# Per-head scores over 32 rows, in interleaved head pairs, in a two-layer decoder kernel

**Trace summary.** How to read it: one execution, slowest core, us unless ns; L and a number is a source line. 1 busy time by engine, 2 the same in 40 slices (tenths; PEclk the granted TensorE clock), 3 DMA queues, 4 the chain that set the end, 5 groups by cost and what they waited for, 6 DMA issues and landing times.

```text
span 5139.0 us, 57903 instructions
## 1 busy us (share of the span) xinstructions
PE 3701.0 (72%) x19488; PEld 2588.0 (50%) x19488; DVE 2670.1 (52%) x5885; ACT 1755.8 (34%) x3107; POOL 824.4 (16%) x1045
## 2 busy tenths in 40 slices
PE   5368577586867768587686867768587686867768
PEld 5246364454645446364454646446364454636445
DVE  0363654646556464654646455464654646455464
ACT  1134333243423334243243424324242333424324
POOL 1110211112021111212102021111212111021111
PEclk9579788797878879788797878879788787978879
DMA  4200000000000000000000000000000000000000
GB/s 139 66 1 5 11 5 11 1 10 6 5 11 5 11 1 5 11 5 11 3 14 1 5 11 5 11 1 5 11 5 11 5 11 1 5 11 5 5 1 5
DMA packets 58455, 58.42 MB, mean 11 GB/s; under 512 B 11937, under 2 KB 54593, under 8 KB 58081
## 3 DMA queue, kind: packets, MB, share of 16 engines
q1 hardware_dynamic: 55906, 45.13, 2.9%
q0 software_dynamic: 2176, 8.39, 0.5%
HBM read 40.91 MB, written 12.59 MB: 10 GB/s over the span
## 4 chain that ended last, share of the span: by engine, by line
issue 58%; PE 15%; DVE 13%; POOL 9%; ACT 1%; POOLq 0%; DVEq 0%; DMA 0%; SPq 0%
PE PS L1005 5%; POOL rstd L725 3%; DVE arena L1562 3%; POOL arena L805 2%; POOL arena L765 2%; POOL XB L729 2%; PE PS L1096 1%; DVE X L1390 1%; PE PS L1202 1%; PE PS L1175 1%; PE PS L1046 1%; PE PS L1108 1%; DVE arena L1559 1%; DVE arena L1589 1%; DVE arena L1573 1%
## 5 line engine op out<-in xcount | busy, mean ns | idle before, releaser
L725 POOL TENSOR_TENSOR rstd<-rstd,mhalf 128x2 f32<-128x2 f32 x224 | 170.9, 763 | 2880.6 <-DVE rstd L1385 2880.6
L1653 DVE TENSOR_REDUCE arena<-PS 128x2 f32<-128x512 f32 x512 | 354.9, 693 | 386.8 <-PE PS L1283 386.8
L1005 PE MATMUL PS<-arena 128*32 128x256 f32 x2048 | 528.6, 385 | 4.2 <-ACT arena L972 3.9
L972 ACT ACTIVATE arena<-PS 128x512 f32<-128x512 f32 x512 | 304.1, 597 | 511.4 <-PE PS L1302 510.3
L1271 PE MATMUL PS<-arena,place 128*97 128x256 bf16 x3072 | 377.3, 272 | 0.0
L1271 PEld LDWEIGHTS PS<-arena,place 128*97 128x97 bf16 x3072 | 339.6, 124 | 5.2
L828 ACT ACTIVATE xT<-PS 128x512 f32<-128x512 f32 x160 | 95.7, 598 | 707.0 <-PE PS L999 707.0
L1005 PEld LDWEIGHTS PS<-arena 128*32 128x32 f32 x2048 | 183.0, 109 | 223.2 <-issue 95.5
L1449 DVE SCALAR_TENSOR_TENSOR arena<-PS,arena 128x384 f32<-128x384 f32 x256 | 142.8, 558 | 279.1 <-PE PS L1097 277.2
L1301 PE MATMUL PS<-arena 97*128 97x256 bf16 x1024 | 255.4, 275 | 22.9 <-ACT arena L980 22.9
L1005 PE MATMUL PS<-xT,inW 128*128 128x256 f32 x1024 | 255.2, 416 | 0.0
(11 more groups left out here) (271 smaller groups left out, 7822.9 us busy)
## 6 DMA issues: line engine op xcount, KB each, us to landing
xall<-in_x POOLq DMA_DIRECT2D x8, 1024.0 KB, 6.4
xin<-in_x SPq DMA_DIRECT2D x32, 256.0 KB
cin<-in_ctx SPq DMA_DIRECT2D x32, 256.0 KB
out_dram<-Y SPq DMA_DIRECT2D x32, 256.0 KB, 2.2
keys_d<-keysS SPq DMA_DIRECT2D x1, 2048.0 KB
vals_d<-valsT SPq DMA_DIRECT2D x32, 64.0 KB
keys<-keys_d SPq DMA_DIRECT2D x32, 64.0 KB
vals<-vals_d SPq DMA_DIRECT2D x32, 64.0 KB
```

What stands on the lines that cost most here:

```text
L725: G.tensor_tensor(rstd[s][:], rstd[s][:], mhalf[:, 0:TB], ALU.pow).then_inc(ln_rstd, 1)
L972: A.activation(PT[s][h % 2], bank(s, h % 2).rearrange("p (t n) -> p t n", t=TB), ACT.Exp, scale=XD ** -0.5).then_inc(pt_made, 1)
L1005: last = T.matmul(dst, lhs(k), rhs(k), start=(k == 0), stop=(k == n - 1))
L1653: V.tensor_reduce(MX[s][:, :, h], bank(s, h % 4).rearrange("p (t n) -> p t n", t=TB), axis=AX.X, op=MAX, negate=True).then_inc(mx_made, 1)
```

**Old kernel.**

| what | before |
|---|---|
| median of three runs | 5141.58 us |
| span of the profiled execution | 5139.0 us |
| TensorE matmul busy | 3701.0 us (72%) |
| VectorE busy | 2670.1 us (52%) |
| ScalarE busy | 1755.8 us (34%) |
| GpSimd busy | 824.4 us (16%) |
| granted TensorE clock, mean of the span | 0.828 |
| score stage of one turn, 1180.30 to 1209.7 us | 29.4 us |
| granted clock, 1180.30 to 1182.30 us | 0.50 |
| granted clock, 1184.50 to 1209.70 us | 1.00 |

**Computes.**

```python
qh = q.reshape(Bq, Sq, nh, dh).transpose(0, 2, 1, 3)      # nh = 8, dh = 32
kh = k.reshape(Bq, Sq, nh, dh).transpose(0, 2, 1, 3)      # k = v = context
vh = v.reshape(Bq, Sq, nh, dh).transpose(0, 2, 1, 3)
...
D = jnp.exp(log_D - max_log_D)                            # decay of the gates, causal
qk = jnp.einsum('bhsd,bhtd->bhst', qh, kh) / jnp.sqrt(jnp.float32(dh))
C = qk * D
normalizer = jnp.maximum(jnp.abs(C.sum(-1, keepdims=True)), jnp.exp(-max_log_D))
h = jnp.einsum('bhst,bhtd->bhsd', C / (normalizer + EPS), vh)
```

**Change tried.** The copies cTh, the constant they were made with and their semaphore are gone. A head's scores contract over its own 32 rows of cT and xT. Heads go in pairs: the matmuls of the two heads alternate, for the scores and for the values, and a pair starts once both of its products are there.

```diff
-                for s in PAIR:
-                    once(g, c_kept, i, s)
-                    for kc in range(KC):
-                        last = G.tensor_tensor(cTh[s][:, MC * kc:MC * (kc + 1), :], cT[s][:, kc, :].unsqueeze(1)
-                                               .broadcast_to([P, MC, S]), headrows[:].unsqueeze(2)
-                                               .broadcast_to([P, MC, S]), MUL)
-                    last.then_inc(ch_made, 1)
...
-                    def scores(h):
-                        kc = h // MC
-                        if h >= 2:
-                            nth(pe, cc_made, i, MH * SLOTS, MH * s + h - 1)
-                        T.matmul(bank(s, h % 2)[:, 0:S], cTh[s][:, h, 0:P], xT[s][:, kc, :], start=True, stop=True)
-                        T.matmul(bank(s, h % 2)[:, S:S + P], cTh[s][:, h, P:S], xT[s][:, kc, P:S],
-                                 start=True, stop=True).then_inc(qk_made, 1)
+                    def scores(p):
+                        for u in range(2):
+                            h = 2 * p + u
+                            if h >= 2:
+                                nth(pe, cc_made, i, MH * SLOTS, MH * s + h - 1)
+                            rows = slice(MD * (h % MC), MD * (h % MC + 1))
+                            T.matmul(bank(s, u)[:, 0:S], cT[s][rows, h // MC, 0:P], xT[s][rows, h // MC, :],
+                                     start=True, stop=True)
+                        for u in range(2):
+                            h = 2 * p + u
+                            rows = slice(MD * (h % MC), MD * (h % MC + 1))
+                            T.matmul(bank(s, u)[:, S:S + P], cT[s][rows, h // MC, P:S], xT[s][rows, h // MC, P:S],
+                                     start=True, stop=True).then_inc(qk_made, 1)
...
                     scores(0)
-                    scores(1)
...
-                    for h in range(MH):
-                        nth(pe, cc_made, i, MH * SLOTS, MH * s + h + 1)
-
-                        dst = bank(s, 2, 2)[2 * MD * (h % 2):2 * MD * (h % 2 + 1), S * (h // 2):S * (h // 2 + 1)]
-                        T.matmul(dst, VA[s][:, 0, h, :], CC[s][:, h, 0:S], start=True, stop=False)
-                        last = T.matmul(dst[:, P:S], VA[s][:, 1, h, :], CC[s][:, h, S:S + P], start=False, stop=True)
-                        if h + 2 < MH:
-                            scores(h + 2)
-                        if s == 0 and h in (1, 3):
-                            cast(1, 2 + h // 2)
-                        if s == 1 and h == 1:
+                    for p in range(MH // 2):
+                        nth(pe, cc_made, i, MH * SLOTS, MH * s + 2 * p + 2)
+                        dst = [bank(s, 2, 2)[2 * MD * u:2 * MD * (u + 1), S * p:S * (p + 1)] for u in range(2)]
+                        for u in range(2):
+                            T.matmul(dst[u], VA[s][:, 0, 2 * p + u, :], CC[s][:, 2 * p + u, 0:S], start=True, stop=False)
+                        for u in range(2):
+                            last = T.matmul(dst[u][:, P:S], VA[s][:, 1, 2 * p + u, :], CC[s][:, 2 * p + u, S:S + P],
+                                            start=False, stop=True)
+                        if p + 1 < MH // 2:
+                            scores(p + 1)
+                        if s == 0 and p < 2:
+                            cast(1, 2 + p)
+                        if s == 1 and p == 0:
                             turn_values(0)
```

More of the change, by code:

```diff
@@ L89, in constants @@
     return {"c_ident": ident, "c_pool": pool.reshape(P, -1), "c_amask": amask.reshape(P, -1),
-            "c_headrows": np.kron(np.eye(MC), np.ones((MD, 1))).astype(f), "c_maxput": maxput, "c_maskrow": maskrow,
+            "c_maxput": maxput, "c_maskrow": maskrow,
             "c_dec": np.hstack([decu, decc]).astype(f),
@@ L123, in build @@
         maskrow = sb("maskrow", [P, 1])
-        headrows = sb("headrows", [P, MC])
         onesrow = sb("onesrow", [1, P])
@@ L266, in _ @@
                 load(maskrow[:], a["c_maskrow"])
-                load(headrows[:], a["c_headrows"])
                 load(dec[:], a["c_dec"])
@@ L507, in build @@
         cT = pair("cT", [P, KC, S])
-        cTh = pair("cTh", [P, MH, S])
         X = pair("X", [P, TB, D])
@@ L635, in build @@
         rm_split, vm_made, hsq_made, sum_read = sems("rm_split", "vm_made", "hsq_made", "sum_read")
-        ch_made, pv_kept, pv_turned = sems("ch_made", "pv_kept", "pv_turned")
+        pv_kept, pv_turned = sems("pv_kept", "pv_turned")
         zeros_set = sem("zeros_set")
@@ L1089, in _ @@
                     once(pe, em_made, i, s)
-                    once(pe, ch_made, i, s)
-                    def scores(h):
-                        kc = h // MC
-                        if h >= 2:
-                            nth(pe, cc_made, i, MH * SLOTS, MH * s + h - 1)
-                        T.matmul(bank(s, h % 2)[:, 0:S], cTh[s][:, h, 0:P], xT[s][:, kc, :], start=True, stop=True)
-                        T.matmul(bank(s, h % 2)[:, S:S + P], cTh[s][:, h, P:S], xT[s][:, kc, P:S],
-                                 start=True, stop=True).then_inc(qk_made, 1)
+                    def scores(p):
[11 more added lines that the diff above has]
+                                     start=True, stop=True).then_inc(qk_made, 1)
```

**Forecast.** The prediction took the score stage as bound by TensorE and the first norm's scalings as on the path. Gains of 2.4 us each made 4.8 a turn, times 16 is 77, so 5065 us, 8 in 10 between 5000 and 5140.

**Effect.** The edit cost 1.1% of the run time.

The changed kernel takes 5198.73 us (median of four runs, 5194.43 to 5199.15) against 5142.39 us before. The ratio is 1.0108, with a 95% interval of 1.0094 to 1.0122: slower by 56 us, or 3.5 us in each of the 16 turns.

The account below looks back on a forecast made before the run.

Parts of the forecast that it names:

- the half clock at the start makes the first pair dearer: Score stage: half clock makes only the first pair dearer; a pair takes 3.1 us, the stage 27 us, 2.4 less.
- The rival: Score stage: TensorE idle over a third of each pair keeps clock 0.50; kernel near 5195 us; chance of slower 0.14.
- The first norm: First layer norm: without GpSimd's copies beside them, VectorE's scalings of X fall from 3.87 to 1.5 us, returning 2.4 per turn.
- The overlaps: Score stage: a pair's score matmuls overlap, 0.75 us instead of 1.3 to 1.5; its value matmuls likely too, another 0.75.
- the overlap of the values: Score stage: value matmuls on two column halves likely overlap; if not, each of eight pairs costs 0.6 us more.

**Why the prediction was wrong, and where it was right.**

**The main cause.** Contracting the scores over 32 rows keeps TensorE at its half clock for the whole score stage, and at half clock the stage takes 34.7 us instead of 28.9. The granted clock there was 1.00 before the change, after the first 4 us, and 0.50 from end to end with it, in all 16 turns of the trace. Two single edits show which part does it: the 32 rows alone, in the old order of heads, took 5412.1 us with TensorE 97% busy at 0.50; the pairs alone, over 128 rows with the copies kept, took 5133.9 us at 1.00. Two kinds of filler show it again: the same added matmuls gave 5081.1 us over 128 rows (clock 0.97 after two pairs) and 5233.7 us over 32 rows (clock 0.50). The two runs that stayed at 0.50, the 32 rows alone and the fillers over 32 rows, did so in 14 of 16 turns each. In the other two the clock rose late in the stage, right behind its eight transposes over 128 rows. Nonzero weights in the rows are not what counts: in the zeroed copies 96 of the 128 rows of each score's stationary operand were zeros, and the clock rose all the same. What the runs leave open is whether the number of rows itself counts or the way the array is set for row groups; only 32 of 128 rows was tried.

The four combinations, in us:

| | heads one by one | heads in pairs |
|---|---|---|
| scores over 128 rows, copies kept | 5142 (before) | 5134 |
| scores over 32 rows, copies dropped | 5412 | 5199 (the change) |

Neither part shows its worth alone. At half clock the pairs save 213 us, as the overlaps there take four half-speed matmuls off each head pair; over 128 rows, with most of the stage at full clock, only 8 us.

**The step that failed: "the half clock at the start makes the first pair dearer", and no more than the first.** The forecast put the score stage at 27 us by pricing all later pairs at the full clock that the kernel before shows from 1184.5 us on. That clock belonged to the full-row matmuls which the change replaces. Measured was 34.7 us, 4.23 us a pair instead of the 3.1 in the forecast. With the clock brought back by fillers over 128 rows a pair took 2.83 us, so the work of a pair was priced well and the clock was not. That the stage then took 27.2 us, next to the 27 of the forecast, is in part luck: two whole pairs at half clock (4.88 us each) instead of one, made up by the cheaper pairs behind them.

**The rival had the time right for the wrong reason.** It said that a clock held at 0.50 would give about 5195 us; 5198.7 was measured. Its price of the half clock was sound (4.4 us a pair and 35 us a stage; 4.23 and 34.7 measured). But it laid the clock to TensorE idling over a third of each pair, and TensorE idled for 19% of the stage. Idling is not the cause: TensorE was busy 81% of the stage both in the changed kernel (0.50) and with pairs alone over 128 rows (which rose to 1.00), and 97% with the 32 rows alone and 95% with the fillers over 32 rows, which both stayed at 0.50. That the time came out within 4 us was luck as far as the cause goes. Its chance, 0.14 for slower, was too small.

**The first norm: right, and a little undersized.** The forecast gave back 2.4 us a turn where VectorE's scaling of X had run beside GpSimd's copies. The scalings fell from 3.87 to 1.20 us (1.5 forecast), and the stretch from X's transposes to the first scores from 21.1 to 18.4 us. Over the 16 turns that is 2.6 us each, about 42 us in all. In the kernel before, a scaling that ran beside a copy of 1.89 us took 1.98 us instead of its usual 0.41, and it ended 0.15 us behind the copy:

```profile
1159.60 1.89 POOL L740 TENSOR_TENSOR cTh<-cT,headrows 128x1024 f32<-128x1024 f32 x1
1159.66 1.98 DVE L1390 TENSOR_SCALAR X<-R,mv,rstd 128x256 f32<-128x256 f32 x1 [0.27 <-POOL rstd L725]
```

The Trainium skill's page "SBUF — State Buffer" (section "SBUF: two separate sides") calls the ports that the two engines share an exclusive lock held for a whole instruction; the two durations agree.

**The overlaps: right.** Two heads' score matmuls took the time of one (1.02 us against 1.01 at half clock), and so did the value matmuls on the two column halves (0.91 and 0.91), which no row of the kernel before had shown. At full clock, in the run with fillers over 128 rows, a pair's scores took 0.85 us and its values 0.80 (0.75 each forecast). The forecast put two heads' scores before the change at 1.3 to 1.5 us; they took 0.85 us a head, 1.7 for two (from 1203.73 to 1204.58 us for one). The Trainium skill's page "TensorEngine Tiling (Array Packing)" (section "Key Properties") says that tiles operate independently; these runs agree. The forecast said that without the overlap of the values most of the gain would go; its own terms, eight pairs at 0.6 us, make 4.8 us a turn, the whole gain that it forecast.

**The rest of the turn.** The forecast left it as it was, and on average over the turns it changed by 0.1 us (0.5 us in the turn shown), though the last transposes of the stage, still at half clock, took 1.97 us instead of 1.09.

**What to carry to other kernels.**

Price a change of a matmul's shape at the clock that the new shape is granted, not at the clock of the stage it replaces. A cut to 32 rows looked free, yet it took the full clock away from a stage even where TensorE was busy 97% of the time. If you want the overlap of row groups, look at the granted clock of that stage afterwards: here throw-away full-row matmuls in the waits turned a loss of 1.1% into a gain of 1.2%.

**What the runs showed of the hardware that was not expected.**

A nearly saturated TensorE can stay at half clock: 48.6 us at 97% busy with 0.50, in 14 of 16 turns, where every score matmul covered 32 rows and every value matmul all 128. The Trainium skill's page "TensorE: Matmul & The Clock Gate" (section "What's actually happening") says that the gate follows how busy the engine has been. The trace of the kernel before agrees, as its clock rose after some 4 us of uninterrupted work; the run with the 32 rows alone does not, and there the measurement decides.
